# Graph network on one core: two of three blocks, not one of two, summed as products of count tiles in the 256-wide layers

### What is the reference?

```python
def _gin_conv(h, src, dst, w, b, eps, n_nodes):
    agg = jax.ops.segment_sum(h[src], dst, num_segments=n_nodes)
    return ((1.0 + eps) * h + agg) @ w + b
h = relu(_gin_conv(x, src, dst, w1, b1, eps1, n))   # 256 -> 512
h = relu(_gin_conv(h, src, dst, w2, b2, eps2, n))   # 512 -> 512
return _gin_conv(h, src, dst, w3, b3, eps3, n)      # 512 -> 256
```

### What does the change do?

Blocks with b % 3 equal to 1 are gathered, all others are dense: 33 dense and 17 gathered blocks where there were 25 of each. The build makes 35 count matrices (those 33 and, for the wide layer, blocks 43 and 49), out of edge lists that are now fetched for all 50 blocks, in ten chunks of five blocks instead of five. The column of zeros behind each gather of the two 256-wide layers is gone. The search for the edge ranges has 10 cuts instead of 11, and small products that pass the beginnings on as ends.

```diff
-CHUNKS_G = 5
+CHUNKS_G = 10
-DENSE = BLOCKS // 2
-CUTS = 2 * CHUNKS_G + 1
+CUTS = CHUNKS_G
+PERIOD = 3
+GATHERED_AT = 1
+TABLED_BLOCKS = [BLOCKS - 2 * TABLED + 1 + 2 * d for d in range(TABLED)]
+DENSE_BLOCKS = [b for b in range(BLOCKS) if b % PERIOD != GATHERED_AT]
+BUILT = sorted({*DENSE_BLOCKS, *TABLED_BLOCKS})
+DENSE = len(BUILT)
...
-                for d in range(DENSE):
+                for d, b in enumerate(BUILT):
                     sp.wait_ge(summed_read, (d + 1) * NH)
-                    sp.dma_start(adjacency[d, :, :], stage[d % 2]...
+                    sp.dma_start(adjacency[b, :, :], stage[d % 2]...
...
-                    if d % PER_CHUNK == PER_CHUNK - 1 and d < DENSE - 1:
-                        copy_lists(d // PER_CHUNK + 1)
+                    if d < DENSE - 1 and BUILT[d + 1] // PER_CHUNK != BUILT[d] // PER_CHUNK:
+                        copy_lists(BUILT[d + 1] // PER_CHUNK)
...
                 def place(b, j):
-                    u, odd = b // 2, 1 - b % 2 if halves else b % 2
-                    return Place(j * 4 + 2 * u + odd, b % 2, j * 2 + u, odd == 1, u % 2, j * 2 + u)
+                    m, at = b // PERIOD, b % PERIOD
+                    dense = at != GATHERED_AT
+                    t = (0 if at < GATHERED_AT else 1) if dense else m % 2
+                    return Place(j * 6 + b, b % 2, j * 3 + b // 2, dense, t, j * 4 + 2 * m + t if dense else j * 2 + m)
...
                                         in_offset=bass.IndirectOffsetOnAxis(ap=record[k.t][:, j, 0:1], axis=0),
                                     ).then_inc(rows_gathered[g][q], 16)
-                                    paused.step(pool.memset(pause, 0.0))
-                            paused.restart()
...
-                            if not isinstance(k.u, int) or k.u < DENSE - 1:
+                            if not isinstance(k.u, int) or k.u < len(DENSE_BLOCKS) - 1:
                                 for r in range(RING):
-                                    load_part(k.u + 1, r)
+                                    load_part(k, r, PERIOD - GATHERED_AT if k.t == 0 else 1)
```

More of the change, by code:

```diff
@@ L101, in build @@
     pairs = nc.dram_tensor("pair_records", (E // ROW + ROWS, 2 * ROW), F32).ap()
-    adjacency = nc.dram_tensor("adjacency", (DENSE, P, BLOCKS * NB), BF16).ap()
+    adjacency = nc.dram_tensor("adjacency", (BLOCKS, P, BLOCKS * NB), BF16).ap()
     spare = nc.dram_tensor("spare", (16, P), F32).ap()
@@ L213, in build @@
             cuts_summed = sem("cuts_summed")
+            begins_ready, begins_turned = sem("begins_ready"), sem("begins_turned")
+            next_ready, ends_shifted = sem("next_ready"), sem("ends_shifted")
             pair_made = sem("pair_made")
@@ L238, in build @@
             below = early_tile("below", [EP, EPP])
-            node = early_tile("node", [EP, 4])
+            node = early_tile("node", [EP, 1])
             which = early_tile("which", [EP, 1], I32)
@@ L243, in build @@
             member_row = early_tile("member_row", [EP, EP])
-            in_order = early_tile("in_order", [EP, CHUNKS_G])
-            node_steps = early_tile("node_steps", [EP, CHUNKS_G])
             code_steps = early_tile("code_steps", [EP, CHUNKS_G])
+            last_place = early_tile("last_place", [1, EP])
+            next_first = early_tile("next_first", [1, CHUNKS_G])
             cut_at = early_tile("cut_at", [EP, CUTS])
@@ L255, in build @@
             first_f = early_tile("first_f", [1, BLOCKS + 1])
-            over_row = early_tile("over_row", [1, DENSE])
-            ends_f = early_tile("ends_f", [1, 2, DENSE])
+            over_row = early_tile("over_row", [1, BLOCKS])
+            ends_f = early_tile("ends_f", [1, 2, BLOCKS])
+            end_copy = early_tile("end_copy", [EP, CHUNKS_G])
             row_steps = early_tile("row_steps", [P, ROWS])
@@ L317, in _ @@
                           allow_small_or_imprecise_dtypes=True).then_inc(masks, 1)
-                pool.iota(in_order[:, :], pattern=[[1, CHUNKS_G]], base=0, channel_multiplier=0,
+                pool.iota(cut_at[:, :], pattern=[[CHUNK * GD, CHUNKS_G]], base=0, channel_multiplier=GD,
                           allow_small_or_imprecise_dtypes=True).then_inc(masks, 1)
-                pool.iota(node_steps[:, :], pattern=[[2 * NB * PER_CHUNK, CHUNKS_G]], base=NB, channel_multiplier=GD,
+                pool.iota(code_steps[:, :], pattern=[[CHUNK * CODES, CHUNKS_G]], base=0, channel_multiplier=CODES,
                           allow_small_or_imprecise_dtypes=True).then_inc(masks, 1)
-                pool.iota(code_steps[:, :], pattern=[[0, CHUNKS_G]], base=GB * CODES, channel_multiplier=CODES,
+                pool.iota(last_place[:, :], pattern=[[1, EP]], base=-(EP - 1), channel_multiplier=0,
                           allow_small_or_imprecise_dtypes=True).then_inc(masks, 1)
@@ L347, in _ @@
                 order.step(dve.tensor_copy(member[:, :], which[:, :]))
[L348 to L352, removed]
+                order.step(dve.tensor_scalar(last_place[:, :], last_place[:, :], 0.0, None, ALU.is_equal))
                 dve.wait_ge(lasts_spread, 1)
@@ L382, in _ @@
                 order.step(dve.scalar_tensor_tensor(cut_count[:, :], cut_row[:, :], float(EPP), cut_count[:, :], ALU.mult, ALU.add))
-                begin, end = cut_count[:, 0:CHUNKS_G], cut_count[:, CHUNKS_G:2 * CHUNKS_G]
+                dve.sem_inc(begins_ready, 1)
+                begin = cut_count[:, :]
                 order.step(dve.tensor_scalar(first_row[:, :], begin, -float(ROW - 1) / 2, 1.0 / ROW, ALU.add, ALU.mult))
                 order.step(dve.tensor_copy(first_row_f[:, :], first_row[:, :]))
-                order.step(dve.scalar_tensor_tensor(over[:, :], first_row_f[:, :], -float(ROW), end, ALU.mult, ALU.add))
+                order.step(dve.memset(next_first[:, :], float(E)))
+                order.step(dve.memset(first_f[:, :], float(E)))
+                dve.wait_ge(begins_turned, 1)
+                order.step(dve.tensor_copy(first_f[:, 0:BLOCKS], banks[2][0:1, 0:BLOCKS]))
+                order.step(dve.tensor_copy(next_first[:, 0:CHUNKS_G - 1],
+                                           first_f[:, PER_CHUNK:BLOCKS].rearrange("o (c q) -> o c q", q=PER_CHUNK)[:, :, 0]))
+                dve.sem_inc(next_ready, 1)
+                dve.wait_ge(ends_shifted, 1)
+                order.step(dve.tensor_copy(end_copy[:, :], banks[4][0:EP, 0:CHUNKS_G]))
+                order.step(dve.scalar_tensor_tensor(over[:, :], first_row_f[:, :], -float(ROW), end_copy[:, :], ALU.mult, ALU.add))
                 order.step(dve.tensor_scalar(over[:, :], over[:, :], float(CAP), None, ALU.is_gt))
@@ L393, in _ @@
                 order.step(dve.tensor_scalar(over_all[:, :], banks[1][0:EP, 0:CHUNKS_G], 1.0, FAR, ALU.min, ALU.mult))
[L394 to L398, removed]
+                order.step(dve.tensor_tensor(code_base[:, :], over_all[:, :], code_steps[:, :], ALU.add))
                 order.step(dve.tensor_copy(first_edge[:, :], first_f[:, :]))
-                order.step(dve.tensor_scalar(over_row[:, :], banks[3][0:1, 0:DENSE], 1.0, None, ALU.min))
-                order.step(dve.memset(dense_ends[:, :, :], 0))
+                order.step(dve.tensor_scalar(over_row[:, :], banks[3][0:1, 0:BLOCKS], 1.0, None, ALU.min))
                 for e in range(2):
[L403 to L406, removed]
+                    order.step(dve.scalar_tensor_tensor(ends_f[:, e, :], first_f[:, e:e + BLOCKS], -float(E), over_row[:, :], ALU.add, ALU.mult))
+                    order.step(dve.tensor_scalar(dense_ends[:, e, :], ends_f[:, e, :], float(E), None, ALU.add))
                 dve.wait_ge(made, 16 * 11)
@@ L415, in _ @@
                 pe.matmul(banks[0][0:EP, 0:EP], all_ones[:, :], lasts[:, :], start=True, stop=True).then_inc(lasts_spread, 1)
+                pe.wait_ge(begins_ready, 1)
+                block_first = banks[2][0:1, 0:BLOCKS].rearrange("o (c q) -> o c q", q=PER_CHUNK)
+                for q in range(PER_CHUNK):
+                    last = pe.matmul(block_first[:, :, q], identity[0:EP, q * GB:q * GB + 1], cut_count[:, :], start=True, stop=True)
+                last.then_inc(begins_turned, 1)
+                pe.wait_ge(next_ready, 1)
+                pe.matmul(banks[4][0:EP, 0:CHUNKS_G], identity[0:EP, 1:EP + 1], cut_count[:, :], start=True, stop=False)
+                pe.matmul(banks[4][0:EP, 0:CHUNKS_G], last_place[:, :], next_first[:, :], start=False, stop=True).then_inc(ends_shifted, 1)
                 pe.wait_ge(cuts_ready, 1)
                 pe.matmul(banks[1][0:EP, 0:CHUNKS_G], same[:, :], over[:, :], start=True, stop=True)
-                pe.matmul(banks[2][0:1, 0:BLOCKS + 1], cut_count[:, CUTS - 1:CUTS], identity[0:EP, 0:BLOCKS + 1], start=True, stop=True)
                 for c in range(CHUNKS_G):
@@ L450, in build, with built_in, groups_of @@
             NH = len(HALVES)
+            def built_in(c):
```

(35 more changed lines are left out.)

### What did one profiled run look like?

The page is one execution under the profiler, slowest core; times in us unless marked ns, Lnnn a source line. Parts: engine busy times, 40 slices in busy tenths (PEclk is TensorE's granted clock), DMA queues, the critical chain, the costliest instruction groups (busy, mean ns, idle before and its releaser), DMA issues. The chain is left out here.

```text
span 4818.1 us, 72474 instructions
## 1 busy us (share of the span) xinstructions
PE 3728.9 (77%) x16919; PEld 2477.0 (51%) x16920; DVE 2133.3 (44%) x7743; ACT 1267.1 (26%) x2537; POOL 2725.8 (57%) x4364
## 2 busy tenths in 40 slices
PE   3976466666666678866899997898998996777777
PEld 1223255555555557855666664444444444555555
DVE  6977566666766663462222221333333322222222
ACT  3962222222222221362333332111111101222221
POOL 4000377777777770035666664677777774666665
PEclk9999777777777779958999998999999998888888
DMA  4431233333333330167777776777877774555554
GB/s 147 170 129 57 71 97 99 98 97 97 98 99 98 97 98 5 34 179 200 219 219 218 217 215 173 214 244 242 245 243 245 244 226 139 163 155 152 153 161 130
DMA packets 357401, 745.12 MB, mean 155 GB/s; under 512 B 80862, under 2 KB 165852, under 8 KB 353953
## 3 DMA queue, kind: packets, MB, share of 16 engines
q0 software_dynamic: 200560, 514.17, 37.6%
q10 hardware_dynamic: 86354, 132.02, 8.7%
q1 hardware_dynamic: 70364, 97.55, 6.2%
HBM read 649.67 MB, written 93.84 MB: 154 GB/s over the span
## 5 line engine op out<-in xcount | busy, mean ns | idle before, releaser
L817 POOL DMA_INDIRECT a_gathered<-table,record x850 | 809.0, 952 | 801.5 <-issue 479.5
L1735 POOL DMA_INDIRECT l_gathered<-table,record x850 | 806.0, 948 | 455.8 <-POOL stats L1739 301.7
L2152 POOL DMA_INDIRECT l_gathered<-table,record x782 | 755.9, 967 | 312.8 <-issue 262.9
L2341 PE MATMUL bank<-l_gathered,l_onehot 128*125 128x512 f32 x1564 | 714.3, 608 | 102.4 <-DMA l_gathered<-table,record 84.1
L1162 PE MATMUL bank<-a_gathered,a_onehot 128*125 128x264 f32 x1700 | 613.8, 523 | 81.2 <-DVE a_gathered L966 81.2
L1943 PE MATMUL bank<-l_gathered,l_onehot 128*125 128x256 f32 (+1 forms) x1275 | 390.0, 463 | 253.4 <-DMA l_gathered<-table,record 253.0
L2341 PEld LDWEIGHTS bank<-l_gathered,l_onehot 128*125 128x125 f32 x1564 | 291.8, 191 | 501.9 <-issue 344.7
L1162 PEld LDWEIGHTS bank<-a_gathered,a_onehot 128*125 128x125 f32 x1700 | 419.8, 259 | 189.7 <-DVE a_gathered L966 51.7
L1848 ACT ACTIVATE l_part<-l_packed 128x1000 fp32r<-128x1000 bf16 (+1 forms) x300 | 314.4, 1071 | 729.2 <-PE bank L1924 620.6
L1943 PEld LDWEIGHTS bank<-l_gathered,l_onehot 128*125 128x125 f32 x1275 | 277.0, 225 | 351.2 <-DMA l_gathered<-table,record 291.5
L1924 PE MATMUL bank<-rows_first,l_part 125*125 125x512 f32 x1250 | 308.1, 405 | 30.9 <-ACT l_part L1848 30.9
(11 more groups left out here) (277 smaller groups left out, 5426.4 us busy)
## 6 DMA issues: line engine op xcount, KB each, us to landing
l_packed<-adjacency ACTq DMA_DIRECT2D x201, 250.0 KB, 4.3
adjacency<-d_stage SPq DMA_DIRECT2D x25, 1562.5 KB, 5.2
l_packed<-adjacency ACTq DMA_DIRECT2D x100, 281.2 KB, 3.1
l_gathered<-table,record POOLq DMA_INDIRECT x1632, 4.4
a_gathered<-table,record POOLq DMA_INDIRECT x850
table<-rows_first POOLq DMA_DIRECT2D x50, 250.0 KB, 3.3
table<-l_work ACTq DMA_DIRECT2D x50, 250.0 KB
l_source_rows<-table ACTq DMA_DIRECT2D x50, 250.0 KB
```

The lines of the kernel that those rows point to most:

```text
L817: pool.indirect_dma_start(out=gathered0[s][:, j * TW:(j + 1) * TW], out_offset=None, in_=table0, in_offset=bass.IndirectOffsetOnAxis(ap=re ...
L1735: pool.indirect_dma_start(out=gathered[g][:, j, :], out_offset=None, in_=table, in_offset=bass.IndirectOffsetOnAxis(ap=record[k.t][:, j, 0 ...
L2152: pool.indirect_dma_start(out=gathered[:, j * w:(j + 1) * w], out_offset=None, in_=table, in_offset=bass.IndirectOffsetOnAxis(ap=record[t] ...
L2341: last = pe.matmul(total[0:NB, 0:w], onehot[t][:, j, :], rows[:, j, :], start=False, stop=(j == T - 1), skip_group_check=True)
```

### How long did it take before?

| | |
|---|---|
| time, median of 3 | 4817.65 us (4813.14 to 4818.0) |
| profiled execution | 4819.76 us, span 4818.1 us |
| TensorE busy | 3728.9 us (77%) |
| GpSimd busy | 2725.8 us (57%) |
| VectorE busy | 2133.3 us (44%) |
| ScalarE busy | 1267.1 us (26%) |
| mean granted TensorE clock | 0.88 |

### Faster or slower?

The kernel now needs 2.8% less time.

The changed kernel takes 4681.27 us (median of 8 runs, 4678.97 to 4685.18), against 4817.4 us before: ratio 0.9721, 95% interval 0.9711 to 0.9732, or 136 us less.

A forecast was written before the change was run, and what follows sets the result against it. The prediction took ScalarE to bind the build, TensorE the first layer, GpSimd the last layer (TensorE after the change). Its terms +100, -121 and -10 gave about -31 us: 4782 us, 8 times in 10 within 4740 to 4822.

The forecast's parts named there:

- The build is bound by ScalarE and costs about 100 us: Build: ScalarE busy 222 of 230 us; ten more matrices 92 us, five chunk turnovers about 1.5 us each, +100 us, nothing overlapping.
- The last layer is bound by GpSimd, and by TensorE after the change: Last layer: gathers with clears and waits take some 24 of 29.3 us a pair; TensorE idles 161 us, binds afterwards.
- The last layer gains 121 us: Last layer: from 733 to 612 us, with 33 dense blocks at 13.2 us and 17 gathered at 9.5, -121 us.
- the 16 us for dense blocks back to back: Last layer after: about 1 us lost at each of 16 places where two dense blocks follow each other.
- The gathered block's price: Last layer: a gathered block costs TensorE 10.6 us, rather 9 once it no longer pauses; 9.5 used in the sum.
- The first layer gains 10 us: First layer, TensorE-bound: eight blocks turned dense add 55 us, 70 us of gather waits go, some waits left: -10 us.
- The feared way to slower: Both layers: ring of three parts not loaded and widened in time, 4 us lost at 16 places, about 4895 us.

### Why the forecast had the direction and missed the size

The main cause of the 136 us is that TensorE hardly waits for GpSimd's gathers any more: in the last layer that wait fell from 181 to 5.5 us. What had held GpSimd up was the wait behind each clear. After every gather GpSimd waited for its own one-column clear, and that stretched a pair of blocks in the last layer from 22.6 to 29.6 us. The longer gaps lie where a quarter or a block begins, so they read as if GpSimd couldn't get the next instructions ready while a gather ran; no trace here shows that step itself. With the clears alone taken out of the kernel before, the time fell from 4818 to 4560 us, 258 less; with the clears kept and only the wait for them taken away (and the clearing of its semaphore) it fell to 4559 us as well.

The change of the blocks relieves the same wait in another way, with fewer gathers. With the waits kept it took off 107 us by itself. Beside the removal of the waits it is no gain: from 4560 to 4681 us it added 121, most of it in the build. The result of 136 is 258 less 121, rounded.

- **The build is bound by ScalarE and costs about 100 us.** The size was right: ten more count matrices made that stage 98.5 us longer, and nothing overlaps it. That ScalarE binds it is not shown. VectorE is as busy there (317 us, ScalarE 312, of 332.5 after), and TensorE's weight loads waited longer for it (81 us) than for ScalarE (21). The price of a matrix was the stage's length divided by 25, so the size did not hang on the engine.
- **The last layer is bound by GpSimd, and by TensorE after the change.** Right as far as it goes: TensorE was busy 75% of that layer before and 97% after, and its wait for gathers fell to 5.5 us. Of GpSimd's 29.6 us a pair, though, 7.0 were the wait behind the clears and not the gathers.
- **The last layer gains 121 us.** This step failed; it gained 210. Two terms were mis-sized. The layer before was put at 733 us, from its first dense matmul on, but GpSimd had been gathering the first block before that, and the layer took 774. Those 41 us were no separate start-up cost: with a dense block put first the kernel before gained only 12 us. The layer after was put at 612 us and took 564. A dense block with its small matmuls costs 12.5 us, not 13.2; a gathered block 7.65 us of matmuls (130.1/17) where 9.5 was taken; and the 16 us for dense blocks back to back weren't lost at all. That is about 70 us less; some 20 us of start, end and the last wait, for which the sum had no term, stood against it.
- **The gathered block's price was read at a low clock.** Before, the granted clock in this layer was 0.86 of full speed, a mean of the levels 1.2 and 2.4 GHz, and 10 gathered matmuls behind a wait took 4.63 us at a granted clock of 0.50; after, it was 0.98, and 34 of them took 7.50 us at 1.00, 2.2 us for ten. The Trainium skill ("TensorE: Matmul & The Clock Gate", Part 1) says that the array runs at 1.2 GHz after idling and at 2.4 GHz when kept busy; the trace agrees, with 0.46 against 0.22 us a matmul.
- **The first layer gains 10 us.** It gained 23. The wait for gathers went as forecast, from 71 to 11 us, but the eight converted blocks added 39 us of TensorE's busy time instead of 55, as the clock rose from 0.93 to 0.97 there too. With the clears alone taken out the clock rose in the same way, and TensorE's busy time for the same 3075 matmuls fell from 717 to 692 us. Converting blocks was a loss in this layer all the same: without clears it takes 727 us with 25 dense blocks and 788 with 33.
- **The removal of the clears stands in no term of the sum.** The forecast never asked what GpSimd would cost with the clears gone and the blocks left alone; measured, that was worth 258 us. It counted a clear as part of a gather's 1.43 us and let the conversion of blocks take the credit for TensorE's freed waits. The gaps at the change of block, 2.58 and 1.70 us before the next instruction of GpSimd, were put down to "issue" in the trace, and so looked like a price of the block and not of the wait. With the clears gone they are 0.30 us.
- **The feared way to slower**, that the ring of three parts starves where two dense blocks meet, did not show: TensorE waited for a widened part only once in each layer, ahead of its first dense block (29.5 and 9.7 us).

### What carries over to other kernels?

When a change does two things that relieve the same engine, price each of them alone before adding: here either one takes away most of TensorE's wait, the cheap one would have given 258 us, and the dear one took 121 of them back. Where an engine's loop waits for that engine's own instruction, look at the gaps that the profile calls issue, at the turn of the loop above all: they may belong to the wait. And let a stage begin where the engine that binds it begins, not where the busiest engine's first large piece of work starts.

### What did the runs show of the hardware?

Here a wait of GpSimd for its own short memset cost far more than the memset. The instruction took 0.12 us and, when not waited for, vanished in the 0.30 us gap between two indirect DMAs; waited for, it cost 7.0 us over the 18 DMAs of a pair of blocks, most of it not beside the wait but where a quarter or a block begins (in the pair measured, gaps of 0.90 us at a quarter and 1.7 to 2.6 us at a change of block, against 0.30).

The Trainium skill ("Perfetto Trace Analysis", sections "Sequencer-only Instruction (DRAIN, etc)" and "DMA Instruction — SWDGE (GPSIMD)") has the sequencer push a DMA into a queue and fetch on, whereas an instruction that it executes itself holds it until its semaphores are there. The traces here agree: with alternating blocks, behind the first block of the last layer, no gap of GpSimd is longer than 0.31 us without the wait, and with it they go up to 2.8 us.
